# A graph layer on one core: an opening in another order, later head stages, and 14 instead of 12 whole steps

## The chip, the cores and the metric

The kernel runs on one core of a Trainium2 chip. The metric is the device time of one execution in microseconds (us), as the median of several runs.

## The reference

One layer of a graph network over 128 nodes of 768 features, in float32. The input x is normalised per row (layer norm), giving xn. Three parts follow.

- A graph attention network of two layers over 4096 edges. Layer 1 has 8 heads: per head h = xn @ W1 (768x768), scores alpha_s and alpha_d (dot products of each row of h with two vectors), leaky_relu of their sum per edge, a softmax over the edges that end in a node, and the sum of h[src] weighted by it; then b1 and elu. Layer 2 multiplies the 6144 hidden features by W2 (6144x768) and does the same with one head.
- A linear attention with 12 heads of 64: q, k, v = xn @ qkv (768x2304) + bias; relu features of q and k by a 64x256 projection plus 0.001; (q features @ k features^T) @ v, divided by its row sum; times proj (768x768) plus bias.
- x plus both, normalised again, through 768 -> 48 -> 768 with gelu, and added once more.

## The kernel before

**Steps.** The weights are 120 blocks of 128x768 (384 KB each). A step multiplies one block with a 128x128 stationary piece and adds into one of two PSUM accumulators `acc`. The order (`GROUPS`, L35): head 0 (steps 0 to 5), q (6 to 11), k (12 to 17), v (18 to 23), heads 1 to 7 (24 to 65), layer 2 (66 to 113), the projection (114 to 119). The last step of head 1 is 29, of head 2 35, and so on to 65 for head 7.

**Split and whole steps.** A split step works in two parts of float32r: ScalarE casts the block to `w_hi` (`split_hi`, L321), VectorE subtracts it to give `w_lo` (`split_lo`, L495), and TensorE does three passes of two matmuls of 384 columns. A whole step (`WHOLE`, L52) multiplies the raw float32 block in one pass of two matmuls, which the trace shows as four, and needs neither ScalarE nor VectorE. ScalarE casts six steps ahead, VectorE five; there are seven buffers of each part and twelve of raw blocks.

**The order of the work.** It is written out by hand. Every engine runs the same loop over the steps i. TensorE does step i and then the stages set for i. ScalarE and VectorE do the stages set for i and then w_hi of step i+6 or w_lo of step i+5. Each engine's instructions run in this order, with semaphores between the engines. `stages_at` (L70) gives a head's stages at its last step plus an offset (`HEAD_AT` for head 0, `BESIDE_AT` for the others, `TAIL_AT` for layer 2), heads in ascending order, and then `pairs_at` (L92) gives those of the linear attention's six pairs of heads, at `PAIR_STARTS` plus the offsets of `PAIR_AT`: features (TensorE, then VectorE) 0, keep_att (ScalarE) 2, pair_products (TensorE) 3, pair_num and divide 5.

A head's stages in turn: take (ScalarE, h from acc), scores (VectorE, two dots with `vecs`), row (TensorE), add_scores (ScalarE), maximum (VectorE), exponent (ScalarE), normalise (VectorE), scale_att (ScalarE), turn_att (TensorE), turned_att (ScalarE), aggregate (TensorE), add_b1 (ScalarE, six activations, the "biases"), elu_exp (ScalarE), elu (VectorE), hidden_hi (ScalarE), hidden_lo (VectorE).

**The tile wk.** One PSUM tile, `wk`, serves the turns of q, k and the attention output, the pair features and the aggregations. `take_wk` (L730) makes TensorE wait until the one before it has been read: a pair's features by VectorE (`feat_ready`), an aggregation by ScalarE's biases (`y_ready`), the turned attention output by VectorE's ao_lo (`aoT_lo_done`). Products of pair t wait for `feat_ready` t+1, keep_att for the products.

**The attention output.** At `AO_TURN` TensorE turns it into wk, ScalarE casts it at `AO_HI` (L432), VectorE subtracts at `AO_LO` (L604).

**Loads.** SP issues nearly all DMAs in one in-order queue (L247): half of x, src, then the blocks; a block waits until the step twelve before it has been used. After block 8 come five small arrays, after block 14 the vectors of head 0, and 14 blocks behind each later head's first block its vectors, which wait for the scores of the head before. ScalarE's queue issues the other half of x and dst (L328, L329).

**The opening.** GpSimd writes constants and the identity, clears `row_sb`, makes `column` and the five pieces of `pick` (unit rows, which add the bias rows to an accumulator), and then waits for the variance to compute rstd. VectorE waits for both halves of x (L482), takes statistics of each half, normalises, compares edges with `column` (the one-hot arrays) and makes the first w_lo. TensorE runs 26 instructions of warm-up until xn is ready, turns it, and begins with the five whole steps 0 to 4.

Of the kernel before, what the change touches and what calls it, by code (L numbers as in the profile page):

```python
# [5 lines left out]
ALU = mybir.AluOpType  # L6
# [44 lines left out]

WHOLE = (0, 1, 2, 3, 4, 27, 33, 38, 43, 48, 53, 58)  # L52
SPLIT = [s not in WHOLE for s in range(len(STEPS))]
# [10 lines left out]
          "scale_att turn_att turned_att aggregate add_b1 elu_exp elu hidden_hi hidden_lo").split()  # L64
HEAD_AT = dict(zip(STAGES, (1, 8, 12, 12, 12, 13, 13, 14, 16, 15, 17, 18, 19, 20, 22, 25)))
BESIDE_AT = dict(zip(STAGES, (1, 2, 5, 4, 5, 6, 6, 7, 9, 8, 10, 10, 13, 14, 16, 19)))
TAIL_AT = dict(zip(STAGES, (0, 1, 2, 2, 3, 3, 6, 5, 6, 6)))
# [10 lines left out]
QK_TAKE, QK_TURN, QK_TURNED, V_TAKE = 0, 2, 1, 2  # L78
PAIR_STARTS = (27, 33, 41, 47, 53, 59)
PAIR_AT = dict(zip("pair_features features pair_products keep_att pair_num divide".split(), (0, 0, 3, 2, 5, 5)))  # L80
AO_TURN, AO_HI, AO_LO = (PAIR_STARTS[-1] + k for k in (6, 7, 6))
FFN_LOADS_AT, CENTRE_AT = 86, 100
# [3 lines left out]
PIECES = ((0, 1), (1, 3), (3, TB))  # L86
COUNT_AT, COUNTED_AT = 4, 9
SMALLS_AFTER, VECS_AFTER, FIRST_VECS_AFTER = 8, 14, 14
ROW_SPLIT_AT, LOW_ROWS_AT = 4, 5
# [7 lines left out]
def build_gps_layer(nc, x, src, dst, w1, w2, qkv, proj, vectors, b1, rows, pm, w_in, b_in, w_out, out):  # L97
    ctx = ExitStack()
    with ctx:
# [92 lines left out]

        x_landed, edges_landed, small_landed, ffn_landed = sem("x_landed"), sem("edges_landed"), sem("small_landed"), sem("ffn_landed")
        raw_landed = [sem(f"raw_landed{i}") for i in range(RAW)]
# [25 lines left out]

        SMALLS = 5
        ROWS, LOW = 5, 32
# [25 lines left out]
        def _(sp):  # L248
            sp.dma_start(x_sb[0:P // 2, :], x[0:P // 2, :]).then_inc(x_landed, 16)
            sp.dma_start(ends[:, 0, :], src).then_inc(edges_landed, 16)  # L250
            smalls = [(b1_sb[:, :, :], b1), (pm_sb[0:MD, :], pm), (pm_sb[MD:P, :], pm),
                      (row_sb[0:ROWS, :], rows), (row_sb[LOW:LOW + ROWS, :], rows)]
            ffn_arrays = [(w_in_sb[:, :, :], w_in), (b_in_sb[:, :], b_in), (w_out_sb[0:HID, :], w_out)]
            for u in range(LOADS):
# [9 lines left out]
                if u >= SINGLE_LOADS:  # L264
                    sp.dma_start(raw[:, u % RAW, :, :], weight_view(u)).then_inc(raw_landed[u % RAW], 16)
                else:
                    for s in range(u * STEPS_PER_LOAD, (u + 1) * STEPS_PER_LOAD):
                        sp.dma_start(raw_of(s), weight_view(u)[:, s % STEPS_PER_LOAD, :]).then_inc(first_landed[s], 16)
                if u == FFN_LOADS_AT:
                    sp.wait_ge(ffn_clear, 2)  # L270
                    for tile, where in ffn_arrays:
                        sp.dma_start(tile, where).then_inc(ffn_landed, 16)
                if u == SMALLS_AFTER:
                    sp.wait_ge(rows_clear, 1)
                    for tile, where in smalls:
                        sp.dma_start(tile, where).then_inc(small_landed, 16)
# [13 lines left out]
        @block_.gpsimd  # L290
        def _(pool):
            nc.gpsimd.memset(minus_half[:, :], -0.5).then_inc(const_ready, 1)
            nc.gpsimd.memset(eps[:, :], FEATURE_EPS).then_inc(const_ready, 1)
            nc.gpsimd.memset(minus_one[:, :], -1.0).then_inc(const_ready, 1)
            nc.gpsimd.memset(ones[:, :], 1.0).then_inc(const_ready, 1)
            pool.wait_ge(const_ready, 4)

            nc.gpsimd.affine_select(out=ident[:, :], in_=ones[:, :], compare_op=ALU.is_equal, fill=0.0,
                                    base=0, pattern=[[-1, P]], channel_multiplier=1).then_inc(ident_ready, 1)
            nc.gpsimd.memset(row_sb[:, :], 0.0).then_inc(rows_clear, 1)  # L300
            nc.gpsimd.iota(column[:, :, :], [[1, P], [0, HOT_PAIR]], base=0, channel_multiplier=0,
                           allow_small_or_imprecise_dtypes=True).then_inc(column_ready, 1)
            pool.wait_ge(ident_ready, 1)
            for r in range(4):
                nc.gpsimd.tensor_scalar(pick[:, r, :], ones[:, :], ident[:, r:r + 1], ident[:, LOW + r:LOW + r + 1],
                                        ALU.mult, ALU.add).then_inc(pick_ready, 1)
            pool.wait_ge(pick_ready, 4)

            nc.gpsimd.tensor_scalar(pick[:, 3, :], pick[:, 3, :].bitcast(F32), ident[:, ROWS - 1:ROWS],
                                    ident[:, LOW + ROWS - 1:LOW + ROWS], ALU.add, ALU.add).then_inc(pick_ready, 1)  # L310
            for n in range(2):
                pool.wait_ge(var_ready, n + 1)
                nc.gpsimd.tensor_tensor(rstd[:, :], vpe[:, :], minus_half[:, :], ALU.pow).then_inc(rstd_ready, 1)
                if n == 0:
                    nc.gpsimd.memset(w_out_sb[:, :], 0.0).then_inc(ffn_clear, 1)
                    nc.gpsimd.memset(f_hid[:, :], 0.0).then_inc(ffn_clear, 1)


        @block_.scalar
        def _(act):  # L320
# [6 lines left out]

            act.dma_start(x_sb[P // 2:P, :], x[P // 2:P, :]).then_inc(x_landed, 16)  # L328
            act.dma_start(ends[:, 1, :], dst).then_inc(edges_landed, 16)  # L329
            act.wait_ge(ident_ready, 1)  # L330
# [70 lines left out]
            for i in range(len(STEPS)):  # L401
                if i == ROW_SPLIT_AT:
                    act.wait_ge(small_landed, 16 * SMALLS)
                    nc.scalar.copy(row_parts[:, :], row_sb[:, :]).then_inc(row_hi_ready, 1)
# [45 lines left out]
        def _(dve):  # L450
# [432 lines left out]
```

## Time and profile before

| | before |
|---|---|
| median of 3 runs | 192.69 us (192.67 to 192.77) |
| profiled execution | 191.55 us, its span 189.8 us |
| TensorE matmul busy | 177.3 us (93%) |
| VectorE busy | 159.6 us (84%) |
| ScalarE busy | 139.3 us (73%) |
| GpSimd busy | 7.4 us (4%) |
| half of x on SP: size, issue to landing | 192 KB, 3.2 us |
| half of x on ScalarE's queue | 192 KB, 4.1 us |
| one head's pair of vectors (`vecs`) | 768 KB |
| DMA from 25 to 30 us | 402 GB/s |

The span runs from the first to the last instruction, the profiled execution's own time is 1.75 us longer. A matmul's end is modelled, so a busy TensorE is not one at its peak.

### The profile page before, as it was taken

How to read it: one execution, taken by the hardware profiler on the slowest of the kernel's cores; microseconds unless marked ns; L12 is line 12 of the kernel's file. 1: busy time of each engine (PE TensorE's matmuls, PEld its weight loads, DVE VectorE, ACT ScalarE, POOL GpSimd, SP SyncE). 2: the span in 40 equal slices, each digit the busy share in tenths (PEclk: the TensorE clock that was granted, in tenths of full speed). 3: DMA queues.
4: the chain of work that ended last, by engine and by line, in shares of the span. 5: the costliest groups of instructions: out<-in, count | busy, mean ns of one | idle time of the engine just before them, and what ended most of it. 6: DMA issues, size and time to landing. Idle time of an engine off the chain costs nothing.

```text
span 189.8 us, 3073 instructions
## 1 busy us (share of the span) xinstructions
PE 177.3 (93%) x1069; PEld 161.6 (85%) x1069; DVE 159.6 (84%) x267; ACT 139.3 (73%) x245; POOL 7.4 (4%) x20
## 2 busy tenths in 40 slices
PE   6699989999999999999999979779999999999973
PEld 6558989997979888889888979569999999999841
DVE  0799989977889879799999995999899997997252
ACT  3256969899265696969889799589999875784440
POOL 8500000000000000000000000000000000000010
PEclk9999999999999999999999999999999999999999
DMA  5999999999959999798969779099999999900002
GB/s 136 348 389 355 407 401 401 401 398 405 368 205 280 374 294 339 230 325 276 348 234 317 300 227 401 35 303 398 352 400 401 401 403 401 385 27 0 0 0 83
DMA packets 19922, 55.75 MB, mean 294 GB/s; under 512 B 2698, under 2 KB 3082, under 8 KB 19908
## 3 DMA queue, kind: packets, MB, share of 16 engines
q1 hardware_dynamic: 19684, 55.36, 80.2%
q10 hardware_dynamic: 224, 0.21, 0.4%
q8 instruction: 8, 0.13, 0.3%
q14 instruction: 6, 0.05, 0.1%
HBM read 55.17 MB, written 0.39 MB: 293 GB/s over the span
## 4 chain that ended last, share of the span: by engine, by line
PE 75%; DMA 8%; DVE 7%; ACT 6%; issue 2%; POOL 0%; DVEq 0%; ACTq 0%
PE acc L714 57%; DMA raw<-in_qkv_dram 6%; PE wk L752 4%; PE wk L762 3%; PE small L776 3%; DMA x_sb<-in_x_dram 2%; ACT w_hi L326 2%; DVE w_lo L498 2%; PE small L785 1%; DVE dump L525 1%; PE plane L739 1%; PE wk L631 1%; ACT yt L379 1%; PE small L831 1%; PE small L810 1%
## 5 line engine op out<-in xcount | busy, mean ns | idle before, releaser
L498 DVE TENSOR_TENSOR w_lo<-raw,w_hi 128x768 fp32r<-128x768 f32 x108 | 98.6, 953 | 6.8 <-ACT w_hi L326 6.2
L326 ACT CAST w_hi<-raw 128x768 fp32r<-128x768 f32 x108 | 87.5, 846 | 11.3 <-PE acc L714 5.8
L714 PE MATMUL acc<-w_hi,xT_hi 128*128 128x384 f32 x108 | 30.5, 363 | 0.0
L714 PE MATMUL acc<-w_lo,xT_hi 128*128 128x384 f32 x108 | 27.6, 336 | 0.0
L714 PE MATMUL acc<-w_hi,xT_lo 128*128 128x384 f32 x108 | 27.6, 335 | 0.0
L714 PE MATMUL acc<-w_hi,hid_hi 128*128 128x384 f32 x96 | 25.1, 342 | 0.5 <-DVE w_lo L498 0.4
L714 PE MATMUL acc<-w_lo,hid_hi 128*128 128x384 f32 x96 | 24.4, 335 | 0.0
L714 PE MATMUL acc<-w_hi,hid_lo 128*128 128x384 f32 x96 | 24.4, 335 | 0.0
L714 PEld LDWEIGHTS acc<-w_hi,xT_hi 128*128 128x128 f32 x108 | 18.0, 190 | 2.2 <-issue 1.3
L714 PEld LDWEIGHTS acc<-w_lo,xT_hi 128*128 128x128 f32 x108 | 19.5, 188 | 0.0
L714 PEld LDWEIGHTS acc<-w_hi,xT_lo 128*128 128x128 f32 x108 | 19.5, 188 | 0.0
L525 DVE CUSTOM_DVE_ANT_0 dump<-h,vecs 128x768 f32<-128x768 f32 x18 | 17.2, 956 | 1.4 <-ACT h L348 1.0
L714 PEld LDWEIGHTS acc<-w_hi,hid_hi 128*128 128x128 f32 x96 | 16.8, 189 | 1.1 <-issue 1.1
L714 PEld LDWEIGHTS acc<-w_lo,hid_hi 128*128 128x128 f32 x96 | 17.4, 188 | 0.0
L714 PEld LDWEIGHTS acc<-w_hi,hid_lo 128*128 128x128 f32 x96 | 17.3, 188 | 0.0
L714 PE MATMUL acc<-raw,xT 128*128 128x384 f32 x48 | 17.0, 490 | 0.0
L379 ACT ACTIVATE yt<-wk,b_sb 128x128 f32<-128x128 f32 x48 | 13.2, 373 | 2.0 <-PE wk L752 2.0
L714 PEld LDWEIGHTS acc<-raw,xT 128*128 128x128 f32 x48 | 8.7, 190 | 4.6 <-issue 0.3
L752 PE MATMUL wk<-attT,h 128*128 128x128 f32 x96 | 12.0, 275 | 0.0
L752 PEld LDWEIGHTS wk<-attT,h 128*128 128x128 f32 x96 | 11.8, 191 | 0.0
L391 ACT ACTIVATE hid_hi<-hf,columns 128x768 fp32r<-128x768 f32 x8 | 7.6, 944 | 2.1 <-DVE hf L556 2.0
L348 ACT COPY h<-acc 128x768 f32<-128x768 f32 x9 | 7.3, 808 | 1.2 <-PE acc L714 1.2
(112 smaller groups left out, 189.4 us busy)
## 6 DMA issues: line engine op xcount, KB each, us to landing
raw<-in_w_dram SPq DMA_DIRECT2D x96, 384.0 KB, 7.1
raw<-in_qkv_dram SPq DMA_DIRECT2D x18, 384.0 KB, 9.9
vecs<-in_vectors_dram SPq DMA_DIRECT2D x9, 768.0 KB, 4.7
raw<-in_proj_dram SPq DMA_DIRECT2D x6, 384.0 KB, 7.3
out_dram<-yt SPq DMA_DIRECT2D x1, 256.0 KB, 2.0
x_sb<-in_x_dram SPq DMA_DIRECT2D x1, 192.0 KB, 3.2
x_sb<-in_x_dram ACTq DMA_DIRECT2D x1, 192.0 KB, 4.1
w_in_sb<-in_w_in_dram SPq DMA_DIRECT2D x1, 144.0 KB, 7.4
```

Of the source, the lines that this page charges most:

```text
L326: nc.scalar.copy(w_hi[:, n % PARTS, :], raw_of(s)).then_inc(hi_done, 1)
L348: nc.scalar.copy(halves(h[:, c % 2, :]), blocks(acc[g % 2])).then_inc(h_ready, 1)
L379: last = nc.scalar.activation(yt[:, t * P:(t + 1) * P], block(wk, t), ACT.Identity, bias=b1_sb[:, c, t:t + 1], scale=1.0)
L391: nc.scalar.activation(hid_hi[:, c * TB:(c + 1) * TB, :].rearrange("p t n -> p (t n)"), hf[:, :], ACT.Identity, bias=minus_one[:, 0:1], sc ...
L498: nc.vector.tensor_tensor(w_lo[:, n % PARTS, :], raw_of(s), w_hi[:, n % PARTS, :].bitcast(F32), ALU.subtract).then_inc(lo_done, 1)
L525: return nc.vector.tensor_tensor_reduce(out=dump[:, :], in0=h[:, c % 2, :], in1=vecs[:, a, :], scale=1.0, scalar=0.0, op0=ALU.mult, op1=AL ...
L631: last = nc.tensor.transpose(block(wk, t), tile[:, t * P:(t + 1) * P], ident[:, :])
L714: last = nc.tensor.matmul(bank[:, a, 0:HALF], left, right[:, a * HALF:(a + 1) * HALF], start=opens and k == 0, stop=closes and k == len(pa ...
L739: nc.tensor.matmul(plane[:, 0:P], alpha[:, 0:1].broadcast_to([P, P]), ident[:, :], start=True, stop=True).then_inc(row_psum, 1)
L752: last = nc.tensor.matmul(block(wk, t), h[:, c % 2, cols], attT[:, :], start=True, stop=True)
L762: last = nc.tensor.matmul(wk[:, h, m * MF:(m + 1) * MF], pm_sb[rows_, m * P:(m + 1) * P], qkT[rows_, t, :, :].rearrange("p a n -> p (a n)" ...
L776: last = nc.tensor.matmul(small[:, h * P:(h + 1) * P], feats[:, h, k_at:k_at + P], feats[:, h, q_at:q_at + P], start=(m == 0), stop=(m == 1))
```

## The change

- x is loaded by columns (384 each) instead of by rows, with a semaphore for each half; VectorE takes statistics of the first half when it has landed. src and dst go on SP's queue behind blocks 0 and 1.
- VectorE clears `row_sb`, `w_out_sb` and `f_hid` and makes `pick`, ahead of the statistics; GpSimd did that before.
- The bias rows stay behind block 8; pm and b1 come behind block 20, and their scaling (`scaled`) at step 18 instead of 9. The vectors of head 0 come behind block 18 instead of 14.
- Head 0's stages from scores on move by 5 steps, those of the other heads from row on by 2, the pair work by 3, the turn of the attention output from step 65 to 74 (its halves to 75 and 76).
- Whole steps: 0 to 4 and then 38, 42, 46, 50, 54, 57, 60, 63, 65 instead of 27, 33, 38, 43, 48, 53, 58.

```diff
-WHOLE = (0, 1, 2, 3, 4, 27, 33, 38, 43, 48, 53, 58)
+WHOLE = (0, 1, 2, 3, 4, 38, 42, 46, 50, 54, 57, 60, 63, 65)
 STAGES = ("take scores row add_scores maximum exponent normalise "
           "scale_att turn_att turned_att aggregate add_b1 elu_exp elu hidden_hi hidden_lo").split()
-HEAD_AT = dict(zip(STAGES, (1, 8, 12, 12, 12, 13, 13, 14, 16, 15, 17, 18, 19, 20, 22, 25)))
-BESIDE_AT = dict(zip(STAGES, (1, 2, 5, 4, 5, 6, 6, 7, 9, 8, 10, 10, 13, 14, 16, 19)))
+HEAD_AT = dict(zip(STAGES, (1, 13, 17, 17, 17, 18, 18, 19, 21, 20, 22, 23, 24, 25, 27, 30)))
+BESIDE_AT = dict(zip(STAGES, (1, 2, 7, 6, 7, 8, 8, 9, 11, 10, 12, 12, 15, 16, 18, 21)))
-PAIR_STARTS = (27, 33, 41, 47, 53, 59)
+PAIR_STARTS = (30, 36, 44, 50, 56, 62)
-AO_TURN, AO_HI, AO_LO = (PAIR_STARTS[-1] + k for k in (6, 7, 6))
+AO_TURN, AO_HI, AO_LO = (PAIR_STARTS[-1] + k for k in (12, 13, 14))
-COUNT_AT, COUNTED_AT = 4, 9
-SMALLS_AFTER, VECS_AFTER, FIRST_VECS_AFTER = 8, 14, 14
+COUNT_AT, COUNTED_AT, SCALED_AT = 4, 9, 18
+ROWS_AFTER, SMALLS_AFTER, VECS_AFTER, FIRST_VECS_AFTER = 8, 20, 14, 18
...
-            sp.dma_start(x_sb[0:P // 2, :], x[0:P // 2, :]).then_inc(x_landed, 16)
-            sp.dma_start(ends[:, 0, :], src).then_inc(edges_landed, 16)
+            sp.dma_start(x_sb[:, 0:HALF], x[:, 0:HALF]).then_inc(x_landed, 16)
...
+                if u < 2:
+                    tile, where = end_arrays[u]
+                    sp.dma_start(tile, where).then_inc(edges_landed, 16)
+                if u == ROWS_AFTER:
+                    sp.wait_ge(rows_clear, 1)
+                    for tile, where in row_arrays:
+                        sp.dma_start(tile, where).then_inc(rows_landed, 16)
...
-            act.dma_start(x_sb[P // 2:P, :], x[P // 2:P, :]).then_inc(x_landed, 16)
-            act.dma_start(ends[:, 1, :], dst).then_inc(edges_landed, 16)
+            act.dma_start(x_sb[:, HALF:D], x[:, HALF:D]).then_inc(x_landed_2, 16)
...
-            dve.wait_ge(x_landed, 32)
+            nc.vector.memset(row_sb[:, :], 0.0).then_inc(rows_clear, 1)
+            nc.vector.memset(w_out_sb[:, :], 0.0).then_inc(ffn_clear, 1)
+            nc.vector.memset(f_hid[:, :], 0.0).then_inc(ffn_clear, 1)
+            dve.wait_ge(const_ready, 4)
+            dve.wait_ge(ident_ready, 1)
+            for r in range(4):
+                nc.vector.tensor_scalar(pick[:, r, :], ones[:, :], ident[:, r:r + 1], ident[:, LOW + r:LOW + r + 1],
+                                        ALU.mult, ALU.add).then_inc(pick_ready, 1)
...
+            dve.wait_ge(x_landed, 16)
             nc.vector.bn_stats(stats[:, 0, :], x_sb[:, 0:HALF])
+            dve.wait_ge(x_landed_2, 16)
             link(nc.vector.bn_stats(stats[:, 1, :], x_sb[:, HALF:D]))
...
+            def scaled():
+                dve.wait_ge(small_landed, 16 * SMALLS)
                 nc.vector.tensor_scalar(b1_sb[:, :, :], b1_sb[:, :, :], 1.0, None, ALU.add).then_inc(bias_ready, 1)
                 nc.vector.tensor_scalar(pm_sb[:, :], pm_sb[:, :], float(MF) ** -0.5, None, ALU.mult)
```

## Rows read from the trace of the kernel before

**Rows 1.** Table of stages: length, then busy us (instructions) per engine, clock, DMA.

```profile
27.10:112.03 84.93, 84.41 (x527) 76.07 (x526) 76.04 (x137) 68.51 (x138) 0.00 (x0) 1.00 0.90 319
112.03:132.85 20.82, 17.14 (x107) 16.18 (x108) 18.43 (x35) 17.82 (x37) 0.00 (x0) 1.00 0.78 287
```

**Rows 2.** Timeline from 0 to 24 us: start, length, engine, line, instruction.

```profile
1.41 0.74 POOL L300 MEMSET row_sb<- 128x768 f32 x1
...
3.62 1.73 POOL L305 TENSOR_SCALAR pick<-ones,ident 128x128 fp32r<-128x128 f32 x4
4.93 0.56 DVE L483 BATCH_NORM_STATS2 stats<-x_sb 128x6 f32<-128x384 f32 x1 [4.93 <-DMA x_sb<-in_x_dram]
5.41 0.54 DVE L484 BATCH_NORM_STATS2 stats<-x_sb 128x6 f32<-128x384 f32 x1
...
23.97 0.23 DVE L510 TENSOR_SCALAR absent<-count 128x128 f32<-128x128 f32 x1
```

**Rows 3.** Timeline of ScalarE, then of TensorE, at the query turn.

```profile
25.07 1.81 ACT L326 CAST w_hi<-raw 128x768 fp32r<-128x768 f32 x2 [1.79 <-DMA raw<-in_qkv_dram]
...
27.63 0.87 PE L631 MATMUL wk<-ident,qk 128*128 128x128 f32 x6 [0.52 <-ACT qk L416]
```

**Rows 4.** Chain of waits: start, length until the next piece, engine, line.

```profile
95.13 0.89 PE small L776 x8
...
97.09 1.34 PE wk L752 x12
98.43 1.29 PE acc L714 x4
99.72 0.22 PE plane L739 x2
99.95 0.39 PE small L785 x4
...
105.95 0.91 PE small L776 x8
...
130.91 8.33 PE acc L714 x48
```

**Rows 5.** Timeline of ScalarE from 95 to 107 us; start to start is the price.

```profile
96.33 1.57 ACT L326 CAST w_hi<-raw 128x768 fp32r<-128x768 f32 x2
97.80 0.94 ACT L391 ACTIVATE hid_hi<-hf,columns 128x768 fp32r<-128x768 f32 x1
98.64 1.64 ACT L379 ACTIVATE yt<-wk,b_sb 128x128 f32<-128x128 f32 x6
100.14 0.40 ACT L355 ACTIVATE score<-plane,alpha 128x128 f32<-128x128 f32 x1
...
101.84 0.45 ACT L360 ACTIVATE expo<-score,columns 128x128 f32<-128x128 f32 x1
...
102.87 0.98 ACT L387 ACTIVATE et<-yt,columns 128x768 f32<-128x768 f32 x1
...
104.00 0.83 ACT L348 COPY h<-acc 128x768 f32<-128x768 f32 x1
104.68 0.88 ACT L326 CAST w_hi<-raw 128x768 fp32r<-128x768 f32 x1
```

**Rows 6.** Timeline of VectorE in the same stretch.

```profile
95.75 0.95 DVE L525 CUSTOM_DVE_ANT_0 dump<-h,vecs 128x768 f32<-128x768 f32 x1
...
97.63 2.69 DVE L498 TENSOR_TENSOR w_lo<-raw,w_hi 128x768 fp32r<-128x768 f32 x3
...
101.12 0.17 DVE L575 RECIPROCAL mrec<-small 128x2 f32<-128x2 f32 x1
...
102.39 0.28 DVE L547 CUSTOM_DVE_ANT_0 score<-expo,count 128x128 f32<-128x128 f32 x1
...
102.80 1.23 DVE L570 TENSOR_SCALAR scratch<-wk 128x1024 f32<-128x1024 f32 x1
...
104.80 0.95 DVE L562 SCALAR_TENSOR_TENSOR hid_lo<-hf,hid_hi 128x768 fp32r<-128x768 f32 x1
```

More of the change, by code:

```diff
@@ L190, in halves @@
             return tile.rearrange("p (a c) -> p a c", a=2)
-        x_landed, edges_landed, small_landed, ffn_landed = sem("x_landed"), sem("edges_landed"), sem("small_landed"), sem("ffn_landed")
+        x_landed, x_landed_2, edges_landed = sem("x_landed"), sem("x_landed_2"), sem("edges_landed")
+        rows_landed, small_landed, ffn_landed = sem("rows_landed"), sem("small_landed"), sem("ffn_landed")
         raw_landed = [sem(f"raw_landed{i}") for i in range(RAW)]
@@ L219, in build_gps_layer @@
         dve_chain = sem("dve_chain")
-        SMALLS = 5
+        SMALLS = 3
         ROWS, LOW = 5, 32
@@ L248, in _ @@
         def _(sp):
-            sp.dma_start(x_sb[0:P // 2, :], x[0:P // 2, :]).then_inc(x_landed, 16)
-            sp.dma_start(ends[:, 0, :], src).then_inc(edges_landed, 16)
-            smalls = [(b1_sb[:, :, :], b1), (pm_sb[0:MD, :], pm), (pm_sb[MD:P, :], pm),
-                      (row_sb[0:ROWS, :], rows), (row_sb[LOW:LOW + ROWS, :], rows)]
+            sp.dma_start(x_sb[:, 0:HALF], x[:, 0:HALF]).then_inc(x_landed, 16)
+            row_arrays = [(row_sb[0:ROWS, :], rows), (row_sb[LOW:LOW + ROWS, :], rows)]
+            smalls = [(pm_sb[0:MD, :], pm), (pm_sb[MD:P, :], pm), (b1_sb[:, :, :], b1)]
+            end_arrays = [(ends[:, 0, :], src), (ends[:, 1, :], dst)]
             ffn_arrays = [(w_in_sb[:, :, :], w_in), (b_in_sb[:, :], b_in), (w_out_sb[0:HID, :], w_out)]
@@ L273, in _ @@
                 if u == SMALLS_AFTER:
-                    sp.wait_ge(rows_clear, 1)
                     for tile, where in smalls:
@@ L299, in _ @@
                                     base=0, pattern=[[-1, P]], channel_multiplier=1).then_inc(ident_ready, 1)
-            nc.gpsimd.memset(row_sb[:, :], 0.0).then_inc(rows_clear, 1)
             nc.gpsimd.iota(column[:, :, :], [[1, P], [0, HOT_PAIR]], base=0, channel_multiplier=0,
                            allow_small_or_imprecise_dtypes=True).then_inc(column_ready, 1)
[L303 to L310, printed above, removed]
             for n in range(2):
@@ L313, in _ @@
                 nc.gpsimd.tensor_tensor(rstd[:, :], vpe[:, :], minus_half[:, :], ALU.pow).then_inc(rstd_ready, 1)
-                if n == 0:
-                    nc.gpsimd.memset(w_out_sb[:, :], 0.0).then_inc(ffn_clear, 1)
-                    nc.gpsimd.memset(f_hid[:, :], 0.0).then_inc(ffn_clear, 1)
         @block_.scalar
@@ L402, in _ @@
                 if i == ROW_SPLIT_AT:
-                    act.wait_ge(small_landed, 16 * SMALLS)
+                    act.wait_ge(rows_landed, 32)
                     nc.scalar.copy(row_parts[:, :], row_sb[:, :]).then_inc(row_hi_ready, 1)
@@ L480, in hot_run @@
                                         ends_of_run.unsqueeze(2).broadcast_to(like), ALU.is_equal).then_inc(hot_ready, 1)
-            dve.wait_ge(x_landed, 32)
+            nc.vector.memset(row_sb[:, :], 0.0).then_inc(rows_clear, 1)
[6 more added lines that the diff above has]
+                                        ALU.mult, ALU.add).then_inc(pick_ready, 1)
+            dve.wait_ge(pick_ready, 4)
+            nc.vector.tensor_scalar(pick[:, 3, :], pick[:, 3, :].bitcast(F32), ident[:, ROWS - 1:ROWS],
+                                    ident[:, LOW + ROWS - 1:LOW + ROWS], ALU.add, ALU.add).then_inc(pick_ready, 1)
+            dve.wait_ge(x_landed, 16)
             nc.vector.bn_stats(stats[:, 0, :], x_sb[:, 0:HALF])
+            dve.wait_ge(x_landed_2, 16)
             link(nc.vector.bn_stats(stats[:, 1, :], x_sb[:, HALF:D]))
@@ L516, in low_rows @@
             def low_rows():
-                dve.wait_ge(small_landed, 16 * SMALLS)
+                dve.wait_ge(rows_landed, 32)
                 dve.wait_ge(row_hi_ready, 1)
@@ L586, in _ @@
                     counts()
+                if i == SCALED_AT:
+                    scaled()
                 if i == FIRST[G_V]:
```

## The prediction

> **What bounds the kernel now.** I read the table of stages first, then the chain of waits, then the timelines of ScalarE and VectorE over one round of the loop. From 27.10 to 112.03 us TensorE is busy 84.41 of 84.93 us and VectorE 76.04, ScalarE 68.51; from 112.03 to 132.85, the passage into layer 2, TensorE is busy only 17.14 of 20.82 us, so 3.68 us stand still there [rows 1]. Elsewhere nothing but the opening and the tail has holes. In the heads a round of six steps lasts 10.82 us (from one turn of pair products to the next, 95.13 to 105.95) [rows 4], and all three engines are in lock: ScalarE's in-order queue takes pair attention, two w_hi, hidden_hi, six biases, scores and so on back to back, VectorE likewise [rows 5, 6]. So an edit in the order of stages is priced by the longest loop of dependences through the three queues, not by busy time alone.
>
> **The front.** VectorE's first statistics start when both halves of x have landed, at 4.93 us, the second at 5.41 [rows 2]. By the table the SP half lands 3.2 us after its issue at 0.80, so at 4.0, the other 4.1 us after 0.81. Cut by columns and with a semaphore each, the first statistics run at 4.0 and the second at 4.93: 0.48 us earlier, and everything behind it to TensorE's first step. VectorE now has three memsets and five pick operations ahead of that. The nearest rows are GpSimd's memset of 128x768, 0.74 us (two of the three are that size, the third I put at 0.2), VectorE's own 128x128 tensor_scalar, 0.23, and GpSimd's four picks, 1.73 for four [rows 2]. From 0.8: two memsets 1.5, a small one 0.2, five picks at 0.23 make 1.15, end at 3.65, before 4.0. At GpSimd's rate for all (1.73 / 4 = 0.43 a pick, 2.2 for five) it ends at 4.7, and the second statistics start at 5.26, only 0.15 earlier than before. I take 0.48, as the picks are VectorE's own form; the bounds are -0.48 and -0.15, and +0.5 if something at the opening that these rows don't show holds VectorE for half a microsecond more.
>
> The Trainium skill ("SBUF — State Buffer", section "SBUF: two separate sides") says that VectorE, in its two-port modes or with two SBUF inputs, and GpSimd share one port pair, that whoever starts first keeps it for the whole instruction, and that the other stands. That speaks against moving memsets and picks beside GpSimd's own opening work: by it one engine's operations would queue behind the other's. The trace of before has no such pair at the opening. By that rule the memsets of 1.7 us could stand between GpSimd and its identity, the picks would begin that much later, and the front would be about 1 us late instead of 0.5 early.
>
> The two edge arrays go onto SP's queue behind loads 0 and 1 instead of ahead of all, and ScalarE issues one DMA less. VectorE's need for them is after the normalisation. If dst lands 1.5 us late, the eight one-hot compares shift by as much, and the five whole steps of 1.29 us each [rows 4] still cover most of it; below nothing it can't bring anything, at worst +0.9. I take 0.
>
> The query turn waited 0.52 us for ScalarE, which had stood 1.79 us for a load of qkv [rows 3]. Ahead of that load the queue now lacks one vector pair (768 KB) and 152 KB of small arrays: 942,000 bytes at the 402 GB/s of the table are 2.3 us, more than the 1.79. The five small DMAs with their wait also no longer stand as one block on SP. So the 0.52 goes; front together -1.0 (range -1.0 to +1.5). The scaling of b1 and pm moves to step 18, 0.5 us of VectorE, hidden by its lead of five steps. If vectors or small arrays landed late there, row 0 at step 22 would be next. The load that ScalarE waited for landed near 26 us (25.07 plus the first of the two casts) and was load 16; load 18 and the vectors stand behind it with the same bytes ahead as load 18 had, so near 28, and the small arrays near 30, while TensorE, at 27.63 after step 13, finishes step 17 after 31 [rows 3].
>
> **Whole steps.** A whole step is 1.29 us of TensorE, a split one 8.33 / 8 = 1.04 [rows 4]: +0.25 for each of the two more, and 0.87 less on VectorE, 0.74 less on ScalarE. In the stretch to step 47 there is one whole step fewer (38, 42, 46 for 27, 33, 38, 43), -0.25, and about as much wait appears at the aggregation of step 47. I take 0 up to there, besides the front.
>
> **The rounds of the heads.** The pair work moves by 3 steps, the head stages by 2. Count from a head's last step L (41, 47, 53, 59). Before: features at L, products L+3, aggregation L+4, and VectorE does features ahead of the two score dots. After: the pair starts at L+3 and its features come on VectorE behind normalise, both dots and divide (all L+2) and hidden_lo (L+3); the aggregation stands at L+6 and, since it shares the PSUM tile wk with the features, waits for VectorE to have read them. keep_att on ScalarE (L+5) waits for the products, which now stand behind that aggregation. That closes a loop, from products to products:
> ScalarE: hand-off and keep 0.31, two w_hi 1.47 (a third is skipped, as 54, 60 or 65 is whole), hidden_hi 0.84, biases 1.50, scores 0.25, take 0.68, exponent to its end 0.45: 5.50 [rows 5].
> VectorE: normalise 0.41, dots 1.88, divide 1.27 - 0.87 = 0.40, hidden_lo 0.87, features 1.23: 4.79 [rows 6].
> TensorE: aggregation 1.34, products 0.89: 2.23 [rows 4]; hand-offs 0.1.
> Sum 12.6 us, against 10.82. Rounds 47 to 53 and 53 to 59: +1.8 each. In 59 to 65, w_lo of step 66 isn't skipped: +0.87, so +2.7. Together +6.3 us, the extra whole steps in it. Before, the features ended at 102.80 + 1.23 = 104.03, and nothing of the sort waited [rows 6]. Nearest bound below: if the features did not sit in the loop, a round costs TensorE's own 10.8 plus 0.25 or 0.5; above: each queue's hand-offs could cost 0.3 more, 13.0.
>
> **Into layer 2.** The attention output's turn moves from step 65 to 74, its halves to 75 and 76; this takes away the place of 3.68 us idle. But head work comes later too, and here no step is whole. From the products of step 65 (zero): ScalarE does 0.31, then w70, hidden_hi, biases, scores, w71, take, w72: 5.5; exponent ends 6.2; with w73, 6.5; then elu_exp and scale_att 1.13 and 0.1 to its end: 8.05 [rows 5]. TensorE has for that time five split steps, a row and a numerator, 5.2 + 0.22 + 0.39 = 5.8 [rows 4]: 2.2 us of waiting for the turned attention. VectorE: normalise 6.65, dots 8.5, divide 8.9, w72, hidden_lo, w73, elu of head 5: 12.5. ScalarE then hidden_hi, biases, scores, w77, w78, exponent: 17.0. VectorE: normalise 17.45, then w78, hidden_lo, w79, elu, w80 at 0.87 each 21.8, and ao_lo 22.75. Only then the aggregation of head 7 (step 77) may take wk: end 24.2. The same work lasted 20.82 + 0.61 (row and numerator, then earlier) = 21.43: +2.8. TensorE alone would need some 17.7 there, so the gain could be -3.7; above, +4. Behind it 42 steps and the tail are as before.
>
> **Sum.** The profiled execution took 191.55 us with a span of 189.8: -1.0 + 0 + 6.3 + 2.8 = +8.1 gives 199.65. The median of the runs, 192.69, lies 1.14 above: 200.8.
>
> **Rivals.** (1) Only the passage. The loop in the rounds doesn't bind because ScalarE and VectorE, with fewer splits, are ahead of my count. For it: VectorE's load falls by 0.87 for each whole step; against it: the loop is made of waits, not of load. -1.0 + 0.5 + 2.8 = +2.3: 195.0. (2) Faster. The turn of the attention output no longer stops VectorE, whose lead carries both passages; the place of decision is whether VectorE has read the features before TensorE comes to the aggregation of step 53. Then the 3.68 go, two whole steps cost 0.5: -1.0 - 3.68 + 0.5 = -4.2: 188.5. For it: 3.68 us idle at just the moved stages [rows 1]; against it: the order of VectorE's queue. (3) The losses cancel the gains (a round loses 0.3, the passage nothing): within 0.2% (0.4 us, about what a measurement can tell), 192.7. (4) The forecast, and on top of it VectorE and GpSimd standing for each other at the opening, by two memsets of 0.74 us, so that the front brings nothing and the statistics come up to 1.5 us later than counted: 200.8 + 1.5 = 202.3. For it: GpSimd works through the same stretch; against it: no row shows the one waiting for the other. This is the rule of the Trainium skill's SBUF page.
>
> **Chances.** Forecast 0.54, with (4) 0.64; their own range 198 to 203.5. Rival 1: 0.16. Rival 2: 0.15. Rival 3: 0.05. Slower 0.80, same 0.05, faster 0.15. The range from 194 to 203.5 takes in the forecast and rival 1.
>
> **What would show it.** In the trace of after: TensorE's aggregation waiting for VectorE's features at steps 53, 59, 65, near 2 us each, and rounds of 12.6 us between products; ScalarE idle 3 us ahead of keep_att; the turned attention of head 6 waiting 2 us and the aggregation of head 7 over 2 us for ao_lo; second statistics at 4.9 us, no wait at the query turn. Wrong: rounds under 11.3 us, or no TensorE idle after step 65. The step I trust least is the passage, whose count runs three times from engine to engine and back.

## The result, and the profile after

The changed kernel takes 203.92 us (median of 4 runs, 203.25 to 205.77) against 192.68 for the kernel before: 1.061 times as long, 95% interval 1.053 to 1.069. Slower was right; 200.8 us was 3.1 too low, and the measured time lies 0.4 us above the stated range. The profiled execution took 203.25 us with a span of 201.2, so 11.7 us more than that of before, where the sum said 8.1. Runs more than 1.5% above the fastest of their kernel are left out of the ratios below.

The page first: busy time per engine, the slices of TensorE and of its clock, the chain by engine, and the two groups whose idle time grew.

```profile
PE 180.9 (90%) x1065; PEld 163.1 (81%) x1065; DVE 161.7 (80%) x273; ACT 138.4 (69%) x243; POOL 3.4 (2%) x12
PE   6999998999999999969979597884899999999973
PEclk9999999999999999999999999999699999999999
PE 48%; DVE 23%; ACT 11%; issue 8%; DMA 7%; DVEq 0%; POOL 0%; ACTq 0%
L764 PE MATMUL wk<-attT,h 128*128 128x128 f32 x96 | 12.8, 284 | 9.3 <-DVE scratch L580 6.7
L390 ACT COPY pair_att<-small 128x256 f32<-128x256 f32 x6 | 2.2, 372 | 19.5 <-PE small L788 19.5
```

TensorE does only 3.6 us more work, but it is 75% of the chain before and 48% after; VectorE and ScalarE have taken its place. The aggregation (L764) now waits for VectorE's reading of the pair features (L580), 6.7 us in four waits, and keep_att (L390) for the pair products, 19.5 us. The clock's row has a slice at 0.6.

The opening, in order of time (start, length):

```profile
1.01 0.70 DVE L476 MEMSET row_sb<- 128x768 f32 x1 [1.01 <-PEq L888]
...
1.40 1.51 POOL L307 IOTA column<- 128x256 bf16 x1
...
2.58 0.98 DVE L482 TENSOR_SCALAR pick<-ones,ident 128x128 fp32r<-128x128 f32 x4
...
3.97 0.56 DVE L489 BATCH_NORM_STATS2 stats<-x_sb 128x6 f32<-128x384 f32 x1
4.44 0.54 DVE L491 BATCH_NORM_STATS2 stats<-x_sb 128x6 f32<-128x384 f32 x1
...
7.60 6.62 PE L726 MATMUL acc<-raw,xT 128*128 128x384 f32 x20
```

Against [rows 2] the second statistics come 0.97 us earlier, since each half of x has landed when VectorE comes to it (3.97 and 4.44 us, with no wait shown), and the first whole step starts at 7.60 instead of 8.90.

One round on ScalarE, to be held against [rows 5]:

```profile
78.34 0.37 ACT L390 COPY pair_att<-small 128x256 f32<-128x256 f32 x1 [3.20 <-PE small L788]
78.61 0.84 ACT L321 CAST w_hi<-raw 128x768 fp32r<-128x768 f32 x1
79.34 0.94 ACT L385 ACTIVATE hid_hi<-hf,columns 128x768 fp32r<-128x768 f32 x1
80.18 1.64 ACT L373 ACTIVATE yt<-wk,b_sb 128x128 f32<-128x128 f32 x6
...
83.34 0.47 ACT L354 ACTIVATE expo<-score,columns 128x128 f32<-128x128 f32 x1
...
91.42 0.37 ACT L390 COPY pair_att<-small 128x256 f32<-128x256 f32 x1 [4.88 <-PE small L788]
...
104.50 0.37 ACT L390 COPY pair_att<-small 128x256 f32<-128x256 f32 x1 [4.88 <-PE small L788]
118.45 0.37 ACT L390 COPY pair_att<-small 128x256 f32<-128x256 f32 x1 [5.01 <-PE small L788]
```

The same round on VectorE (its counterpart is [rows 6]), then the aggregation on TensorE:

```profile
83.84 0.29 DVE L557 CUSTOM_DVE_ANT_0 score<-expo,count 128x128 f32<-128x128 f32 x1
...
84.39 0.96 DVE L535 CUSTOM_DVE_ANT_0 dump<-h,vecs 128x768 f32<-128x768 f32 x1
...
86.68 0.95 DVE L572 SCALAR_TENSOR_TENSOR hid_lo<-hf,hid_hi 128x768 fp32r<-128x768 f32 x1
87.55 1.22 DVE L580 TENSOR_SCALAR scratch<-wk 128x1024 f32<-128x1024 f32 x1
...
88.91 1.58 PE L764 MATMUL wk<-attT,h 128*128 128x128 f32 x12 [1.81 <-DVE scratch L580]
```

This is the loop: keep_att at 78.34, exponent until 83.81, features until 88.77, aggregation from 88.91, products, and keep_att again at 91.42. From one keep_att to the next it takes 13.08, 13.08 and 13.95 us; 10.82 before. ScalarE stands still for 4.9 us of each round.

In the passage into layer 2, TensorE's long waits and then the stretch behind the last of them (length; busy us of TensorE, weight load, VectorE, ScalarE, GpSimd; clock, DMA):

```profile
126.54 0.33 PE L756 MATMUL plane<-ident,att 128*128 128x128 f32 x1 [2.21 <-ACT att L358]
...
137.49 0.33 PE L756 MATMUL plane<-ident,att 128*128 128x128 f32 x1 [0.80 <-ACT att L358]
141.47 1.95 PE L764 MATMUL wk<-attT,h 128*128 128x128 f32 x12 [2.59 <-DVE ao_lo L616]
...
142.76:146.17 3.41, 3.41 (x14) 3.41 (x13) 0.61 (x2) 2.71 (x8) 0.00 (x0) 0.53 0.98 381
```

Behind the wait of 2.59 us the granted clock is 0.53 for 3.4 us, that is 1.2 instead of 2.4 GHz nearly throughout; TensorE does 14 matmuls there. Nothing in the passage of before fell so: 1.00 over 20.82 us with 3.68 idle in shorter pieces, the longest 1.22 [rows 1].

### The profile page after: what moved, and what is told of

It is laid out like the page before. It is cut to its first block, busy times and chain, and to the rows that moved or that the text cites. A ratio compares the mean times of both kernels' runs of the same rounds, so it can differ in the third digit from the quotient of the medians.

```text
span 201.2 us, 3060 instructions
## 1 busy us (share of the span) xinstructions
PE 180.9 (90%) x1065; PEld 163.1 (81%) x1065; DVE 161.7 (80%) x273; ACT 138.4 (69%) x243; POOL 3.4 (2%) x12
## 4 chain that ended last, share of the span: by engine, by line
PE 48%; DVE 23%; ACT 11%; issue 8%; DMA 7%; DVEq 0%; POOL 0%; ACTq 0%
PE acc L726 35%; DMA raw<-in_qkv_dram 6%; PE wk L764 5%; DVE w_lo L505 5%; DVE dump L535 4%; ACT yt L373 4%; ACT w_hi L321 3%; PE small L788 3%; DVE scratch L473 2%; DVE scratch L580 2%; DVE hid_lo L572 2%; DMA x_sb<-in_x_dram 2%; ACT expo L354 1%; PE wk L774 1%; DVE hf L566 1%
## 5 line engine op out<-in xcount | busy, mean ns | idle before, releaser
L505 DVE TENSOR_TENSOR w_lo<-raw,w_hi 128x768 fp32r<-128x768 f32 x106 | 96.8, 952 | 11.8 <-ACT w_hi L321 10.8
L321 ACT CAST w_hi<-raw 128x768 fp32r<-128x768 f32 x106 | 87.7, 850 | 11.7 <-PE acc L726 6.4
L726 PE MATMUL acc<-w_hi,xT_hi 128*128 128x384 f32 x104 | 29.5, 364 | 0.0
L726 PE MATMUL acc<-w_hi,xT_lo 128*128 128x384 f32 x104 | 26.6, 336 | 0.0
L726 PE MATMUL acc<-w_lo,xT_hi 128*128 128x384 f32 x104 | 26.5, 336 | 0.0
L726 PE MATMUL acc<-w_hi,hid_hi 128*128 128x384 f32 x96 | 26.1, 353 | 0.4 <-DVE w_lo L505 0.4
L764 PE MATMUL wk<-attT,h 128*128 128x128 f32 x96 | 12.8, 284 | 9.3 <-DVE scratch L580 6.7
L764 PEld LDWEIGHTS wk<-attT,h 128*128 128x128 f32 x96 | 11.8, 195 | 11.0 <-issue 11.0
L726 PE MATMUL acc<-raw,xT 128*128 128x384 f32 x56 | 20.0, 492 | 0.0
L390 ACT COPY pair_att<-small 128x256 f32<-128x256 f32 x6 | 2.2, 372 | 19.5 <-PE small L788 19.5
L726 PEld LDWEIGHTS acc<-raw,xT 128*128 128x128 f32 x56 | 10.0, 190 | 5.4 <-issue 0.7
L549 DVE SCALAR_TENSOR_TENSOR expo<-score 128x128 f32<-128x128 f32 x9 | 2.6, 289 | 8.4 <-ACT score L349 8.4
```

Of the source, the lines that this page charges most:

```text
L321: nc.scalar.copy(w_hi[:, n % PARTS, :], raw_of(s)).then_inc(hi_done, 1)
L390: nc.scalar.copy(pair_att[:, :, :].rearrange("p a n -> p (a n)"), small[:, 0:2 * P]).then_inc(pair_att_ready, 1)
L505: nc.vector.tensor_tensor(w_lo[:, n % PARTS, :], raw_of(s), w_hi[:, n % PARTS, :].bitcast(F32), ALU.subtract).then_inc(lo_done, 1)
L549: link(nc.vector.scalar_tensor_tensor(out=leaky[:, :], in0=score[:, :], scalar=SLOPE, in1=score[:, :], op0=ALU.mult, op1=ALU.max))
L726: last = nc.tensor.matmul(bank[:, a, 0:HALF], left, right[:, a * HALF:(a + 1) * HALF], start=opens and k == 0, stop=closes and k == len(pa ...
L764: last = nc.tensor.matmul(block(wk, t), h[:, c % 2, cols], attT[:, :], start=True, stop=True)
```

## The experiments

In these experiments the kernel before had medians of 192.1 to 192.2 us.

**The opening alone.** The changed kernel with everything in the order of steps put back:

```diff
-WHOLE = (0, 1, 2, 3, 4, 38, 42, 46, 50, 54, 57, 60, 63, 65)
+WHOLE = (0, 1, 2, 3, 4, 27, 33, 38, 43, 48, 53, 58)
-PAIR_STARTS = (30, 36, 44, 50, 56, 62)
+PAIR_STARTS = (27, 33, 41, 47, 53, 59)
...
-ROWS_AFTER, SMALLS_AFTER, VECS_AFTER, FIRST_VECS_AFTER = 8, 20, 14, 18
+ROWS_AFTER, SMALLS_AFTER, VECS_AFTER, FIRST_VECS_AFTER = 8, 20, 14, 14
```

(HEAD_AT, BESIDE_AT and AO_TURN, AO_HI, AO_LO are those of before as well.)

> The changed opening alone: x by columns, memsets and picks on VectorE, edges and small arrays later on SP's queue (scaling at step 18); whole steps, head stages, pair starts, the attention output's turn and the place of head 0's vectors as before. In the changed kernel's trace the first whole step starts at 7.60 us instead of 8.90. Theory (the opening is a gain of 1.3 us and the order of stages loses all the rest): 191.2 us, TensorE's holes at steps 65 to 75 as before. Rival (the gain at the opening is eaten further on, since the loads of q, k, v bind, which the 0.64 us wait at the turn of k in the changed kernel speaks for): 192.3 to 192.7.

Measured: 190.83 us, 0.992 of before (0.990 to 0.995). The opening is a gain, of 1.35 us by these medians, and it isn't eaten later. So the order of steps, the whole steps and the place of head 0's vectors with it, costs the changed kernel 13.1 us (203.92 less 190.83).

**keep_att one step later.**

```diff
-PAIR_AT = dict(zip("pair_features features pair_products keep_att pair_num divide".split(), (0, 0, 3, 2, 5, 5)))
+PAIR_AT = dict(zip("pair_features features pair_products keep_att pair_num divide".split(), (0, 0, 3, 3, 5, 5)))
```

> The changed kernel with keep_att one offset later (3 instead of 2), so that ScalarE does hidden_hi, biases and scores of a round before it waits for the pair products, not behind them. Theory (the loop products, keep_att, biases, take, exponent, normalise, dots, hidden_lo, features, aggregation sets the round): the biases then start at the end of the aggregation, some 2 us earlier, the rounds 47 to 65 fall from 13.1, 13.1, 13.9 us to TensorE's own 11.1, 11.1, 11.6, and the wait for the turned attention behind step 70 shrinks; in all 195 to 197 us. Rival (VectorE's order alone, dots and hidden_lo ahead of the features, costs the time, whatever ScalarE waits for): 203 to 204.

Measured: 196.97 us, 1.024 of before (1.018 to 1.030); 7 us back from one digit, inside the theory's range. In its timeline of ScalarE and TensorE keep_att no longer waits in these rounds, comes every 11.5 us and in the last round after 12.3 (11.1 and 11.6 were expected), and TensorE's waits for the features are short:

```profile
80.46 0.41 ACT L390 COPY pair_att<-small 128x256 f32<-128x256 f32 x1
92.00 0.37 ACT L390 COPY pair_att<-small 128x256 f32<-128x256 f32 x1
103.49 0.37 ACT L390 COPY pair_att<-small 128x256 f32<-128x256 f32 x1
115.78 0.41 ACT L390 COPY pair_att<-small 128x256 f32<-128x256 f32 x1
...
87.71 1.57 PE L764 MATMUL wk<-attT,h 128*128 128x128 f32 x12 [0.28 <-DVE scratch L580]
...
99.20 1.58 PE L764 MATMUL wk<-attT,h 128*128 128x128 f32 x12 [0.19 <-DVE scratch L580]
111.56 1.58 PE L764 MATMUL wk<-attT,h 128*128 128x128 f32 x12 [0.81 <-DVE scratch L580]
```

The rival, that VectorE's order alone costs the time, is out.

**The aggregation behind the products.**

```diff
-BESIDE_AT = dict(zip(STAGES, (1, 2, 7, 6, 7, 8, 8, 9, 11, 10, 12, 12, 15, 16, 18, 21)))
+BESIDE_AT = dict(zip(STAGES, (1, 2, 7, 6, 7, 8, 8, 9, 11, 10, 13, 13, 15, 16, 18, 21)))
```

> The changed kernel with the aggregation and the biases of heads 1 to 7 one step later (offset 13 instead of 12), so that the aggregation stands behind the pair products and behind one more step. Theory: the shared tile wk no longer puts the aggregation (1.6 us after a wait) between the features and the products; rounds of about 11.8, 11.8, 12.6 us, in all 199 to 201 us, with the passage into layer 2 no shorter. Rival (the features are late anyway and everything behind them waits the same): 203.5 to 205.

Measured: 200.67 us, 1.044 of before (1.036 to 1.051), inside the theory's range. But its rounds were 12.5, 12.7 and 14.0 us and not 11.8, 11.8 and 12.6, so the total fell into the range by luck. ScalarE's exponent now comes 6.03 us behind keep_att (90.56 to 96.59) instead of 5.00 (78.34 to 83.34), and ScalarE's scores wait 11.0 us in all for the row, 3.6 in the changed kernel:

```profile
90.56 0.37 ACT L390 COPY pair_att<-small 128x256 f32<-128x256 f32 x1 [3.32 <-PE small L788]
...
96.59 0.46 ACT L354 ACTIVATE expo<-score,columns 128x128 f32<-128x128 f32 x1
...
ACT score L349 <- PE plane L751: 11.0, 7, 3.4
```

The row stands behind the moved aggregation on TensorE, so the aggregation left the loop at one place and a part of it came back at another.

**The twelve whole steps of before** in the changed order:

```diff
-WHOLE = (0, 1, 2, 3, 4, 38, 42, 46, 50, 54, 57, 60, 63, 65)
+WHOLE = (0, 1, 2, 3, 4, 27, 33, 38, 43, 48, 53, 58)
```

> The changed kernel with the twelve whole steps of before. Theory (the loop through ScalarE and VectorE sets the rounds, and whole steps shorten it where one falls on it): step 54, 60 or 65 is split again and puts a w_hi of 0.74 and in part a w_lo of 0.87 into the loop, rounds of 13.9, 13.9, 14.7 us: 205.5 to 206.5 us. Rival (whole steps only cost TensorE 0.25 us each): 203.4.

Measured: 207.38 us, 1.080 of before (1.073 to 1.088), 3.5 us more than with fourteen and 0.9 above the theory's range. The first two rounds are what the loop says:

```profile
77.76 0.37 ACT L390 COPY pair_att<-small 128x256 f32<-128x256 f32 x1 [2.27 <-PE small L788]
91.72 0.37 ACT L390 COPY pair_att<-small 128x256 f32<-128x256 f32 x1 [5.01 <-PE small L788]
105.67 0.38 ACT L390 COPY pair_att<-small 128x256 f32<-128x256 f32 x1 [5.01 <-PE small L788]
122.34 0.37 ACT L390 COPY pair_att<-small 128x256 f32<-128x256 f32 x1 [7.00 <-PE small L788]
```

13.96 and 13.95 us where 13.9 was expected. The third, 16.67 instead of 14.7, has the clock near half in it: behind a wait of 3.04 us it is 0.58 for 4.1 us, and aggregation and products take 4.1 us there, 2.5 in the rounds ahead. So some 1.6 of the 3.5 us is the clock. The two rounds at a clock of 1.00 are 0.9 us longer each all the same: here a whole step, which TensorE pays with 0.25 us, saves the kernel more than it costs, since it takes a w_hi and sometimes a w_lo out of the loop.

**Idle matmuls in the waits.** Ahead of two waits of head 7 in the changed kernel TensorE multiplies the identity by ones into a tile not in use:

```diff
+            def fill(n):
+                for _ in range(n):
+                    nc.tensor.matmul(small[:, 0:P], ident[:, :], ones[:, :], start=True, stop=True)
...
             def turn_att(c):
+                if c == 7:
+                    fill(4)
                 pe.wait_ge(att_ready, c + 1)
...
                 pe.wait_ge(attT_ready, c + 1)
+                if c == 7:
+                    fill(12)
                 take_wk(y_ready, c + 1)
```

> The changed kernel with idle matmuls (identity by ones into the then unused tile small) ahead of two waits of the passage into layer 2: 4 ahead of the turned attention of head 7, 12 ahead of the aggregation of head 7, which fill its 2.6 us wait for ao_lo at 0.22 us each and make nothing later by more than 0.2 us. Theory (TensorE's clock fell to half in the changed kernel for 3.4 us right behind that wait, since the engine had stood still): the granted clock stays at 1.00 there and the time falls by 1 to 1.7 us, to 202.3 to 202.9 us. Rival (the fall is not tied to that wait): 203.9 or a little more, and half a clock somewhere all the same.

Measured: 202.24 us, 1.052 of before (1.047 to 1.058), 1.7 us less than the changed kernel. The stretch that held the half clock has 1.00:

```profile
138.47 2.84 PE L756 MATMUL small<-ones,ident 128*128 128x128 f32 x24
141.15 1.60 PE L772 MATMUL wk<-attT,h 128*128 128x128 f32 x12
...
131.00:146.00 15.00, 14.16 (x97) 13.39 (x97) 12.19 (x19) 13.30 (x29) 0.00 (x0) 1.00 1.02 377
```

From the start of head 7's aggregation to the end of the span it takes 58.15 us here and 59.73 in the changed kernel: the stretch at half clock cost 1.6 us. The four runs are 201.42 and 201.57 us with a mean clock of 1.000, 202.91 and 203.28 with 0.992: in those the clock was lower somewhere else, and they take 1.6 us more. The changed kernel's own runs line up the same way: 203.25 and 203.52 at 0.990, 204.31 at 0.983, 205.77 at 0.966. The clock is not all of the spread, as the kernel before ran from 191.5 to 193.5 us in these experiments at a clock of 1.000.

The length of a wait doesn't tell by itself whether the clock falls behind it. With twelve whole steps it stayed at 1.00 behind waits of 2.45 and 2.69 us in the rounds; with the aggregation behind the products it was 0.59 for 3.3 us behind one of 2.00.

**The dots behind the features.**

```diff
-BESIDE_AT = dict(zip(STAGES, (1, 2, 7, 6, 7, 8, 8, 9, 11, 10, 12, 12, 15, 16, 18, 21)))
+BESIDE_AT = dict(zip(STAGES, (1, 4, 7, 6, 7, 8, 8, 9, 11, 10, 12, 12, 15, 16, 18, 21)))
```

> The changed kernel with the two score dots of VectorE at offset 4 instead of 2 for heads 1 to 7, so behind the pair features instead of ahead of them. Theory: the loop loses the dots' 1.88 us, the rounds 47 to 65 fall from 13.1, 13.1, 13.9 to about 11.2, 11.2, 12.0 us, in all 197.5 to 199 us. Rival (the dots only change places and TensorE waits for w_lo or row instead): 202 to 204.

Measured: 196.88 us, 1.024 of before (1.020 to 1.028), 1 us better than the range of the theory. The rounds:

```profile
77.66 0.37 ACT L390 COPY pair_att<-small 128x256 f32<-128x256 f32 x1 [2.28 <-PE small L788]
88.70 0.37 ACT L390 COPY pair_att<-small 128x256 f32<-128x256 f32 x1 [2.84 <-PE small L788]
99.78 0.37 ACT L390 COPY pair_att<-small 128x256 f32<-128x256 f32 x1 [2.88 <-PE small L788]
111.68 0.37 ACT L390 COPY pair_att<-small 128x256 f32<-128x256 f32 x1 [2.98 <-PE small L788]
```

11.04, 11.08 and 11.90 us against 11.2, 11.2, 12.0. This takes the loop apart at another link, with the same 7 us.

**The turn of the attention output behind the last aggregation.**

```diff
-AO_TURN, AO_HI, AO_LO = (PAIR_STARTS[-1] + k for k in (12, 13, 14))
+AO_TURN, AO_HI, AO_LO = (PAIR_STARTS[-1] + k for k in (22, 23, 24))
```

> The changed kernel with the attention output's turn at step 84 (halves at 85 and 86) instead of 74, behind the last aggregation, which then need not wait for ao_lo. Theory: the 2.6 us wait at step 77 and the half clock behind it go, VectorE has 1 us less ahead of w_lo 78 and on: 200.5 to 201.5 us. Rival (ScalarE and VectorE are late for the head work of that passage anyway, and the wait moves to the aggregation's attention or to w_lo): 203 to 204.

Measured: 198.92 and 199.72 us at a mean clock of 0.999, and 203.43 and 202.16 us at 0.983 and 0.990. The first two are 1.037 of before (1.031 to 1.043). The aggregation of head 7 has no wait left; 1.3 of the 2.6 us moved to the turned attention ahead of it (2.08 instead of 0.80):

```profile
136.71 0.33 PE L756 MATMUL plane<-ident,att 128*128 128x128 f32 x1 [2.08 <-ACT att L358]
137.95 1.50 PE L764 MATMUL wk<-attT,h 128*128 128x128 f32 x12
```

The two runs lie 4.6 us under the changed kernel, more than I had expected (2.4 to 3.4), but not all of that is the wait: against the filled kernel's two runs at full clock it is 2.2 us. The median of all four, 200.94, is 3.0 us under. The half clock is off its place, and two of four runs had a lower one elsewhere.

**The order of before, the new opening, and that late turn.** From the kernel with the opening alone:

```diff
-AO_TURN, AO_HI, AO_LO = (PAIR_STARTS[-1] + k for k in (6, 7, 6))
+AO_TURN, AO_HI, AO_LO = (PAIR_STARTS[-1] + k for k in (25, 26, 27))
```

> The order of before with the changed opening (190.8 us) and with the attention output's turn at step 84 instead of 65, halves at 85 and 86. Theory (the turn at 65 stops VectorE for 2.2 us and TensorE for 0.95, and the waits for the row and for the turned attention behind it are its echo): most of the 3.7 us idle between steps 65 and 76 goes, 187 to 188.5 us. Rival (these waits come from VectorE's full load, not from the turn): 190 us.

Measured: 188.75 us, 0.982 of before (0.978 to 0.985), 0.3 us above the theory's range. Its profiled execution took 191.75 us at a clock of 0.990; waits of 0.19, 0.16 and 1.08 us are left in its passage. So what the change aimed at in the passage was right: with the head stages where they were, a turn behind the last aggregation brings 2.1 us. Whether a turn at 74 would do in this order wasn't run; it would stand ahead of the aggregation of head 7, at 75 here, and share wk with it.

**Both links undone, then with the late turn too.** keep_att at offset 3 and the dots at 4 in the changed kernel; the second kernel has the turn at 84 besides.

> The changed kernel with keep_att at offset 3 and the score dots at offset 4 together. Each alone gave 197.0 and 196.9 us. Theory (both sit on one loop, so the second brings little in the rounds once TensorE itself sets them, and more in the passage): 194.5 to 196.5 us, no wait of TensorE for the pair features left. Rival (two losses that add up): 190.

> As the kernel with both offsets changed, and the attention output's turn at step 84 instead of 74. Theory (the rest of the loss is the wait for ao_lo of 2.6 us and the half clock that follows it): 191 to 193 us, which is the level of the kernel before, two whole steps more (+0.5) and the opening (-1.3) included. Rival (the later stages keep a loss of their own in the passage): 194 or more.

Measured: 192.80 us, 1.003 of before (1.000 to 1.006), and 189.05 us, 0.981 of before (0.975 to 0.987). Both are better than either theory's range, the first by 1.7 us, the second by 2.0. From 196.9 to 192.8: I had taken the links to cover each other more than they do. In the first kernel TensorE has no wait for the features left, and its last long one is the same as ever:

```profile
116.35 0.33 PE L756 MATMUL plane<-ident,att 128*128 128x128 f32 x1 [0.39 <-ACT att L358]
...
130.50 2.90 PE L764 MATMUL wk<-attT,h 128*128 128x128 f32 x12 [2.90 <-DVE ao_lo L616]
```

The turned attention of head 6 waits 0.39 us there, not 2.21: in the passage, too, ScalarE's place behind the products was most of the wait. It is 0.48 with keep_att moved alone and still 2.21 with the dots moved alone. The step to 189.05 is 3.75 us for a wait of 2.9; the ten runs with that wait have a mean clock of 0.981 to 0.991, the four without it 0.999 or 1.000.

**Step 65 whole** in the best of these:

```diff
-WHOLE = (0, 1, 2, 3, 4, 27, 33, 38, 43, 48, 53, 58)
+WHOLE = (0, 1, 2, 3, 4, 27, 33, 38, 43, 48, 53, 58, 65)
```

> The best kernel so far (order of before, changed opening, attention output turned at step 84: 188.7 us) with step 65 whole too. Theory (VectorE and ScalarE come late out of step 65, which the 1.1 us wait for the turned attention of head 7 shows, and a whole step there gives them 0.87 and 0.74 us): 188.3 us, a gain of 0.4 at most, as TensorE pays 0.25. Rival (the wait hangs on the order alone): 189.0.

Measured: 188.20 us, 0.977 of before (0.971 to 0.984). It is the fastest kernel of this study, but 0.5 us under 188.75 with runs from 187.8 to 189.3 doesn't settle whether step 65 does it; the wait for the turned attention is still 1.03 us.

## Why the prediction was right or wrong

**The front: right in direction, low at its first term, and one term missing.** 0.48 us was forecast for the statistics; it is 0.97, because the second half of x lands 3.3 us after its issue, not the 4.1 that I carried over from the rows cut by partitions. VectorE's clears and picks end at 3.95, 0.3 us later than counted and just ahead of the statistics at 3.97: a longer list would have set the time. The first step is 1.3 us earlier; the other 0.3 is the next paragraph. Further on the query turn's wait of 0.52 is gone, but the turn of k waits 0.64 for ScalarE, behind loads of qkv, which I hadn't named. Up to step 47 I set one whole step fewer (-0.25) against a wait at its aggregation; that wait is 0.68. To the products of step 47 I had -1.0; against the kernel before, whose rounds counted back from step 65 put that point at 79.0, they end at 78.3: -0.7.

**The port rule (rival 4): no loss in the changed kernel, but the kernel before had the pair.** GpSimd's iota of 1.51 us has the same length before and after, and now lies beside VectorE's second memset and its first pick; its other opening operations are as long as they were, and that pick takes 0.41 us against 0.33 to 0.34 for the next. I had written that the trace of before has no such pair at the opening. It has one, at the normalisation (before, then after):

```profile
6.98 0.74 POOL L315 MEMSET w_out_sb<- 128x768 f32 x1
7.07 1.39 DVE L470 TENSOR_SCALAR hf<-x_sb,mv,rstd 128x128 f32<-128x128 f32 x3 [0.69 <-POOL rstd L313]
...
6.10 1.06 DVE L464 TENSOR_SCALAR hf<-x_sb,mv,rstd 128x128 f32<-128x128 f32 x3 [0.68 <-POOL rstd L311]
```

The first of VectorE's three operations takes 0.87 us beside GpSimd's memset, and 0.35 in the changed kernel and in every experiment, where that memset is no longer there. So moving it off GpSimd brings the 0.3 us that the sum for the front lacked. That the memset is the cause is argued from these rows; no run moves it alone. The Trainium skill's "SBUF — State Buffer", section "SBUF: two separate sides", has the rule that of a VectorE operation in a two-port mode and a GpSimd operation the one that starts first keeps the shared ports and the other stands. By that rule, if the normalisation runs in such a mode, which the trace doesn't say, the moved memset was a gain here and not a risk, and this row agrees: VectorE's operation ends 0.22 us behind the memset. Rival 4, and the estimate of a front 1 us late, priced the rule by VectorE's own memsets; a memset has no input in SBUF, so the rule as quoted reaches it only in a two-port mode, and beside them the rows show no stand.

**The rounds: the loop was the right one, its terms together 0.46 us small.** +6.3 forecast, +7.65 measured (2.26, 2.26, 3.13 over 10.82). ScalarE's part is 5.49 us against 5.50. VectorE's is 4.93 against 4.79, all of it in normalise (0.55 to the dots, where I had 0.41). TensorE's is the mis-sized term: 88.91 to 91.40 is 2.49 against 2.23. I took the aggregation's 1.34 us from a chain, end to end [rows 4]; its own length there is 1.50, of which 0.16 lies beside the end of the matmuls ahead. Behind a wait nothing overlaps it, and it takes 1.58. The hand-off ahead of it takes 0.14. ScalarE stands 4.9 us ahead of keep_att, where I had 3. Two experiments cut the loop at keep_att and at the dots and got 7 us back each, one put a w_hi back into it and lengthened two rounds by what the count said; that is shown, not argued.

**The passage: right in its waits, low in size.** 2.2 us for the turned attention was forecast, 2.21 measured; the wait for ao_lo is 2.59. From the products of step 65 to the end of head 7's aggregation I counted 24.2 us; it is 25.0 (118.43 to 143.42): ao_lo ends 0.15 later than counted, the aggregation behind its wait is again 0.24 longer, and 0.4 is the falling clock on it. So +3.6 instead of +2.8. (In the count 5.5 and 6.5 lack the first 0.31 of ScalarE; 8.05 has it in.)

**Missed altogether: TensorE's clock.** I forecast waits of 2 us and more and gave no step to what the clock does behind them. Behind the passage I wrote "as before"; it took 0.8 us more to the end of the span, where the filled kernel, at full clock, takes 0.4 less than before. With the 0.4 on the aggregation that makes 1.6 us for one stretch at half speed. That some runs have more of it is in line with a median (203.92) above the profiled run (203.25).

**Also not forecast: 0.3 us outside the span.** The execution's time outside the span grew from 1.75 to 2.05 us. That is not the clock: it is 1.7 to 1.8 in all runs of the kernels with 12 whole steps, those at a clock of 0.967 too, and 2.0 to 2.2 in all with 13 or 14, those at 1.000 too. Why is open.

The sum in measured terms: -0.7 + 7.65 + 3.6 + 0.8 + 0.3 = 11.65 of 11.7. The steps of the prediction that failed are three terms of its sum: the rounds (6.3 against 7.65), mostly by the aggregation's duration behind a wait; the passage (2.8 against 3.6), by that and by the clock; and the time behind the passage, put at nothing and 0.8 through the clock. The mechanism of the loss, the loop and the wait for ao_lo, was right.

**Rivals.** Only-the-passage is out by the rounds, faster by the wait at step 53 and by the time. But the latter's reason, that the old turn at 65 echoes through the passage, was true: moved alone it brings 2 us (190.83 to 188.75).

## What to carry to other kernels

In a schedule written out by hand, trace the chain through the in-order queues back to its own start and add it up: that loop, and not the busiest engine, sets a round, and one stage placed ahead of a wait it doesn't need can hold up all three engines (here keep_att, worth 7 us). Take durations behind a wait from rows behind a wait: a chain counts an operation from the end of the one ahead, and what ran beside that is missing in its figure. Look for two engines beside each other in the rows of the kernel at hand before ruling a contention out. Before moving a consumer, ask what else the tile that it reads is for: the shared PSUM tile made an aggregation wait for an unrelated read.

## What the runs showed of the hardware

The granted clock of TensorE fell to half, 1.2 GHz, for 3.41 us behind a wait of 2.59 us and stayed at 1.00 when the same wait was filled with idle matmuls; that stretch cost 1.6 us. In other kernels it fell behind a wait of 2.00 us and stayed at 1.00 behind one of 2.69. Executions of the changed kernel differ by 2.5 us, the longer ones at a lower mean clock (0.990 to 0.966). An aggregation of twelve matmul instructions is 1.50 us long in a stream, where it adds 1.34 to the chain, and 1.58 behind a wait. A 128x128 float32 tensor_scalar of VectorE took 0.87 us when GpSimd's memset of 128x768 had started 0.09 ahead of it, and 0.35 without; GpSimd's iota took 1.51 with VectorE's memset beside it and without. Halves of x of 192 KB cut by columns over 128 partitions landed 3.2 and 3.3 us after issue, those cut by rows over 64 partitions 3.2 and 4.1; the queues around them differ too, so the cause of this is open.
